# Second image's output accumulated in PSUM by products with a diagonal, and the scan's chunk ends in pairs

### What does this kernel compute?

```python
# _L0_conv_ref: attention of 8 heads over 3 x 3 windows, with projections
def s6_scan(x, A, Bv, Cv, Dv, res_scale):          # x: [N, L, C]
    dr = Dv + res_scale
    def step(h, xt):
        h = h @ A + Bv * xt
        return (h, Cv * h + dr * xt)
    return scan(step, zeros, x over L)
# _L1_conv_ref: s6_scan along every column, every row, the diagonal and the antidiagonal;
# the four results are added at their tokens
x = x + _L0_conv_ref(_gn(x), ...)
x = x + _L1_conv_ref(_gn(x), ...)
```

### What was edited?

The second image's sums leave VectorE, ScalarE and, but for the lines, GpSimd. TensorE forms each output tile of 128 tokens by 96 channels in PSUM, token-major: `own` times the identity, and for each image row the columns' states and the rows' states times a diagonal matrix of C (`c_diag`). Two copies take the tiles out, one on VectorE and one on ScalarE, and two stores write them, 384 bytes per token. The scan of the second image gets A^8: chunk ends 3, 5 and 7 first get their chunk's neighbour (`pairs`), and `both` then takes on two chunk ends per step from one source. The first image's last sum, weighing and line sums move earlier; its transposes stand behind the second scan's products as before.

```diff
+def paired_pieces(chunks, length, groups):
...
+    def pairs(name, c0, c1, *needs):
+        piece(name, [length], slice(c0 + 1, c1, 2), ends, slice(c0, c1 - 1, 2), last, *needs)
+
+    def both(c, *needs):
+        piece(f"both{c}", [length, 2 * length], slice(c, c + 2), ends, slice(c - 1, c), last, *needs)
+
+    def rest(c, need):
+        piece(f"rest{c}", list(range(1, length)), slice(c, c + 1), slice(0, last), slice(c - 1, c), last, need)
+
+    for j in range(1, last):
+        for n in range(len(groups)):
+            inside(n, j)
+    inside(0, last)
+    inside(1, last)
+    pairs("pairs0", 0, 4, f"inside0.{last}", f"inside1.{last}")
+    inside(2, last)
+    rest(1, f"inside0.{last}")
+    both(2, "pairs0")
+    pairs("pairs1", 4, 8, f"inside1.{last}", f"inside2.{last}")
+    rest(2, "pairs0")
+    both(4, "both2", "pairs1")
+    rest(3, "both2")
+    rest(4, "both2")
+    both(6, "both4")
+    for c, need in ((5, "both4"), (6, "both4"), (7, "both6")):
+        rest(c, need)
...
+    y_t = out.rearrange("b (t r) w c -> b (r w) t c", r=P // W)
...
+        DOWN_CHUNKS = [(0, 4), (4, 8)]
+        LINE_CHUNKS = [(0, 3), (3, 6), (6, 8)]
+        TILES = N_TOK // P
+        OWN_AT = {16: (0, 2), 18: (2, 3)}
+        COLUMNS_AT = {13: (0, 2), 16: (2, 3), 18: (3, 4)}
...
+            def open_tiles(u):
+                nc.tensor.matmul(tile(TILES // 2 * u), blank[:, :], blank[:, 0:C], start=True, stop=False)
+
+            def out_own(t0, t1):
+                group = next(n for n, (c0, c1) in enumerate(LINE_CHUNKS) if t1 <= c1)
+                pe.wait_ge(lines_added[1], 2 + 2 * min(group + 1, len(LINE_CHUNKS) - 1))
+                if t1 == TILES:
+                    pe.wait_ge(last_lines, 2)
+                for t in range(t0, t1):
+                    nc.tensor.matmul(tile(t), own[:, 1, P * t:P * t + P], ident[0:C, 0:C], start=False, stop=False)
+
+            def out_columns(c0, c1):
+                pe.wait_ge(scan_add[1], pieces_through(PIECES[1], c1 - 1))
+                for h in range(CHUNK * c0, CHUNK * c1):
+                    part = slice(W * (h % CHUNK), W * (h % CHUNK) + W)
+                    nc.tensor.matmul(tile(h // CHUNK)[part], state[:, 1, h // CHUNK, h % CHUNK, 0:W], c_diag[:, :], start=False, stop=False)
+
+            def out_rows(u):
+                pe.wait_ge(scan_add[1], len(PIECES[1]))
+                for h in range(H // 2 * u, H // 2 * (u + 1)):
+                    part = slice(W * (h % CHUNK), W * (h % CHUNK) + W)
+                    done = nc.tensor.matmul(tile(h // CHUNK)[part], rows(1, 0, W)[:, :, h], c_diag[:, :], start=False, stop=(h >= H // 2 * (u + 1) - CHUNK))
+                done.then_inc(tiles_done, 1)
...
             for p in range(len(PIECES[1])):
                 scan_product(1, p)
+                if p == 4:
+                    pe.wait_ge(scan_add[0], len(PIECES[0]))
+                    open_tiles(1)
+                if p in COLUMNS_AT:
+                    out_columns(*COLUMNS_AT[p])
+                if p in OWN_AT:
+                    out_own(*OWN_AT[p])
             for u in range(2):
-                out_transposes(0, u)
-            keep_busy(12, scan_ps)
-            for u in range(2):
-                out_transposes(1, u)
+                out_transposes(u)
+            out_columns(4, 6)
+            out_own(LINE_CHUNKS[1][0], LINE_CHUNKS[1][1])
+            out_rows(0)
+            out_columns(6, TILES)
+            out_own(LINE_CHUNKS[2][0], TILES)
+            out_rows(1)
...
+            def tiles_copy():
+                act.wait_ge(tiles_done, 2)
+                n = TILES // 2 * C
+                nc.scalar.activation(by_token[:, 1, n:2 * n], OUT_BANKS[1][1][:, 0:n], ACT.Copy).then_inc(tiles_copied[1], 1)
...
+                    scan_sum(0, next(rest))
             for p in range(len(PIECES[1])):
                 scan_sum(1, p)
-                if p == 1:
-                    scan_sum(0, next(rest))
                 if p == 2:
                     gains(1)
-            add_down(1, *DVE_CHUNKS)
-            weigh_lines()
-            add_lines()
-            for u in range(2):
-                finish(u)
+            add_lines(*LINE_CHUNKS[-1])
+            tiles_copy()
...
             pool.wait_ge(guarded2, 2)
             inverse_root(gn2[:, 1, :], rstd2)
             scan_inputs(1)
-            pool.wait_ge(lines_added[0], 2)
-            add_down(0, 0)
             own_lines(1)
...
+            add_lines(0, weighed_lines[:, 0], 0, CHUNKS)
+            pool.wait_ge(own_ready[1], 1)
+            pool.wait_ge(line_terms[1], 2)
+            add_lines(1, direct[:, 1], 0, CHUNKS)
+            finish(0)
+            for n, chunks in enumerate(LINE_CHUNKS[:-1]):
+                pool.wait_ge(lines_added[1], 2 + 2 * n)
+                pool.wait_ge(line_terms[1], 3 + n)
+                add_lines(1, weighed_lines[:, 1], *chunks)
+                if n == 0:
+                    finish(1)
```

More of the change, by code:

```diff
@@ L25, in after, with scan_pieces, piece @@
         eng.wait_ge(semaphore, count)
-def scan_pieces(chunks, length, groups, ends_first):
+def scan_pieces(chunks, length, groups):
     pieces, place, last = [], {}, length - 1
-    def piece(name, powers, c0, c1, j, shift, src_j, *needs):
+    def piece(name, powers, to, steps, source, source_step, *needs):
         place[name] = len(pieces)
-        pieces.append((powers, c0, c1, j, shift, src_j, max([place[n] + 1 for n in needs], default=0)))
+        pieces.append((powers, to, steps, source, source_step, max([place[n] + 1 for n in needs], default=0)))
@@ L37, in inside @@
     def inside(c):
         return f"inside{next(n for n, (c0, c1) in enumerate(groups) if c0 <= c < c1)}.{last}"
-    def end(c, powers):
-        before = inside(0) if c == 1 else f"end{c - 1}"
-        piece(f"end{c}", powers, c, c + 1, length - len(powers), 1, last, before, *([inside(c)] if inside(c) in place else []))
     for j in range(1, length):
         for n, (c0, c1) in enumerate(groups):
-            if ends_first and (j, n) == (last, len(groups) - 1):
-                end(1, [length])
-            piece(f"inside{n}.{j}", [1], c0, c1, j, 0, j - 1, *([f"inside{n}.{j - 1}"] if j > 1 else []))
+            piece(f"inside{n}.{j}", [1], slice(c0, c1), slice(j, j + 1), slice(c0, c1), j - 1, *([f"inside{n}.{j - 1}"] if j > 1 else []))
@@ L51, in scan_pieces @@
     for c in range(1, chunks):
[L52 to L59, removed]
+        piece(f"end{c}", list(range(1, length + 1)), slice(c, c + 1), slice(0, length), slice(c - 1, c), last,
+              inside(0) if c == 1 else f"end{c - 1}", inside(c))
@@ new lines, in scan_pieces, with piece, inside @@
+    return pieces
+def paired_pieces(chunks, length, groups):
+    pieces, place, last = [], {}, length - 1
+    ends = slice(last, length)
+    def piece(name, powers, to, steps, source, source_step, *needs):
+        place[name] = len(pieces)
+        pieces.append((powers, to, steps, source, source_step, max([place[n] + 1 for n in needs], default=0)))
+    def inside(n, j):
+        c0, c1 = groups[n]
+        piece(f"inside{n}.{j}", [1], slice(c0, c1), slice(j, j + 1), slice(c0, c1), j - 1, *([f"inside{n}.{j - 1}"] if j > 1 else []))
+    def pairs(name, c0, c1, *needs):
[21 more added lines that the diff above has]
+        rest(c, need)
+    assert chunks == 8
@@ L60, in scan_pieces @@
     return pieces
 def pieces_through(pieces, chunk):
-    return max(n for n, p in enumerate(pieces) if p[1] <= chunk < p[2]) + 1
+    return max(n for n, p in enumerate(pieces) if p[1].start <= chunk < p[1].stop) + 1
 def conv_attention_scan(nc, ins, out, shape, heads, depth, groups):
@@ L151, in conv_attention_scan @@
         fixed = sb("fixed", [C, N_TOK])
-        powers = sb("powers", [C, 6, C])
+        powers = sb("powers", [C, 8, C])
         made_vecs = sb("made_vecs", [C, 2])
-        A1, T1, A2, T2, A3, A4 = range(6)
-        POWER = {1: A1, 2: A2, 3: A3, 4: A4}
+        A1, T1, A2, T2, A3, A4, T4, A8 = range(8)
+        POWER = {1: A1, 2: A2, 3: A3, 4: A4, 8: A8}
         vecs = sb("vecs", [C, 5])
@@ L192, in conv_attention_scan @@
         direct = sb("direct", [C, 2, 2, H])
-        weighed_lines = sb("weighed_lines", [C, 2, H])
+        weighed_lines = sb("weighed_lines", [C, 2, 2, H])
+        c_diag = sb("c_diag", [C, C])
         own = sb("own", [C, 2, N_TOK])
         weighed = sb("weighed", [C, 2, N_TOK])
-        y_cm = sb("y_cm", [C, 2, NJ, P])
+        y_cm = sb("y_cm", [C, NJ, P])
         score_ps = pb("score_ps", 2)
@@ L201, in conv_attention_scan @@
         SCAN_BANKS = [[scan_ps], [v_ps, score_banks[0], qt_ps, score_banks[1]]]
-        OUT_BANKS = [[job_ps, pt_ps], [qt_ps, op_ps]]
+        OUT_BANKS = [[job_ps, pt_ps], [op_ps, scan_ps]]
         LAST = SLOTS - 1
@@ L267, in conv_attention_scan @@
         own_ready = [sem("own_ready0"), sem("own_ready1")]
[L268 to L271, removed]
```

(177 more changed lines are left out.)

### What did one profiled run look like?

The page is one execution under the profiler, slowest core; times in us unless marked ns, Lnnn a source line. Parts: engine busy times, 40 slices in busy tenths (PEclk is TensorE's granted clock), DMA queues, the critical chain, the costliest instruction groups (busy, mean ns, idle before and its releaser), DMA issues.

```text
span 112.2 us, 3985 instructions; the slowest of 8 cores (111.4 to 112.2 us)
## 1 busy us (share of the span) xinstructions
PE 103.1 (92%) x1613; PEld 84.0 (75%) x1613; DVE 71.9 (64%) x181; ACT 64.8 (58%) x133; POOL 44.6 (40%) x53
## 2 busy tenths in 40 slices
PE   6989999699999979999989999899988999899970
PEld 6978667488788867868967888576966888679960
DVE  0345562456679678666664858887656878966860
ACT  0072978549745636778467668737454326693951
POOL 7008689702030547320312157230323007568840
PEclk9999999999999999999999999999999999999998
DMA  2754000531530025000530044230300000000033
GB/s 70 179 102 132 0 6 2 141 101 44 147 89 10 3 75 138 4 6 0 132 94 21 21 107 121 63 75 21 90 6 0 9 3 0 0 0 9 0 140 140
DMA packets 10164, 6.45 MB, mean 58 GB/s; under 512 B 1337, under 2 KB 9913, under 8 KB 10146
## 3 DMA queue, kind: packets, MB, share of 16 engines
q1 hardware_dynamic: 10002, 6.00, 20.1%
q10 hardware_dynamic: 144, 0.20, 0.6%
HBM read 1.36 MB, written 0.79 MB: 19 GB/s over the span
## 4 chain that ended last, share of the span: by engine, by line
PE 65%; ACT 8%; DVE 6%; DMA 6%; SPq 5%; issue 5%; DVEq 2%; POOL 1%; ACTq 0%
PE v_ps L478 7%; PE op_ps L502 7%; PE qt_ps L467 6%; DMA v_sb<-v_tok 6%; SPq L426 5%; PE score_ps L457 5%; PE pt_ps L615 5%; PE job_ps L547 5%; PE scan_ps L601 4%; PE pt_ps L489 4%; PE score_ps L601 4%; PE op_ps L526 4%; ACT state L792 3%; PE qt_ps L601 2%; PE scan_ps L547 2%
## 5 line engine op out<-in xcount | busy, mean ns | idle before, releaser
L1139 POOL TENSOR_TENSOR probs<-probs,mx 128x480 f32<-128x480 f32 (+1 forms) x17 | 16.0, 943 | 45.1 <-DVE mx L906 45.0
L900 DVE TENSOR_TENSOR probs<-score_ps,fixed_in 128x480 f32<-128x480 f32 (+1 forms) x17 | 10.6, 624 | 9.4 <-PE score_ps L457 9.4
L748 ACT ACTIVATE v_tok<-v_ps 120x512 f32<-120x512 f32 (+1 forms) x12 | 7.2, 599 | 9.7 <-PE v_ps L478 7.1
L478 PE MATMUL v_ps<-weights,xw 99*120 99x256 f32 (+1 forms) x48 | 12.5, 384 | 0.1
L739 ACT ACTIVATE q_sb<-qt_ps 128x256 f32<-128x256 f32 x16 | 6.2, 386 | 10.4 <-PE qt_ps L467 10.3
L502 PE MATMUL op_ps<-v_sb,pt_sb 128*32 128x66 f32 x480 | 10.1, 223 | 1.6 <-issue 1.0
L502 PEld LDWEIGHTS op_ps<-v_sb,pt_sb 128*32 128x32 f32 x480 | 7.7, 108 | 4.9 <-issue 4.2
L467 PE MATMUL qt_ps<-xp,weights 99*128 99x128 f32 x64 | 11.0, 294 | 0.0
L906 DVE TENSOR_REDUCE mx<-probs 128x8 f32<-128x480 f32 (+1 forms) x17 | 10.6, 622 | 0.5
L734 ACT ACTIVATE probs<-probs 128x480 f32<-128x480 f32 (+1 forms) x17 | 9.8, 577 | 1.8 <-POOL probs L1139 1.8
L457 PE MATMUL score_ps<-k_bd,q_sb 64*32 64x120 f32 x512 | 10.6, 270 | 0.1
(11 more groups left out here) (138 smaller groups left out, 211.6 us busy)
## 6 DMA issues: line engine op xcount, KB each, us to landing
v_sb<-v_tok SPq DMA_DIRECT2D x24, 123.8 KB, 2.6
out<-by_token SPq DMA_DIRECT2D x4, 192.0 KB, 1.9
v_sb<-v_tok SPq DMA_DIRECT2D x8, 82.5 KB
by_token<-in_x SPq DMA_DIRECT2D x1, 384.0 KB, 4.5
v_sb<-v_tok SPq DMA_DIRECT2D x8, 41.2 KB
weights<-in_weights SPq DMA_DIRECT2D x1, 297.0 KB
by_token<-in_x ACTq DMA_DIRECT2D x1, 192.0 KB, 3.0
by_token<-in_x SPq DMA_DIRECT2D x1, 192.0 KB, 3.6
```

Of the source, the lines that this page charges most:

```text
L478: done = nc.tensor.matmul(dst, xw[:, g % 2, 2 * pair + t, 0:KC * (r1 - r0)], wv.rearrange("c (j e d) -> c e j d", e=2, d=depth), start=Tru ...
L900: nc.vector.tensor_tensor(by_bank(probs[:, s % 2, heads_of(g), 0:NK], g), scores_of(g), by_bank(mask[:, heads_of(g)], g), ALU.add)\
L1139: nc.gpsimd.tensor_tensor(scores, scores, mx[:, s % 2, heads_of(g)].unsqueeze(2).broadcast_to(list(scores.shape)), ALU.subtract)\
```

### How long did it take before?

| | before |
|---|---|
| median of 3 runs | 113.61 us (113.56 to 114.14) |
| profiled execution, its own time | 113.71 us |
| its span, slowest core | 112.2 us |
| granted TensorE clock, 96 to 110 us | 1.00 |
| busy: TensorE, VectorE, ScalarE, GpSimd | 92%, 64%, 58%, 40% |
| queue of value loads, inputs and outputs (q1) | 10,002 packets, 6.00 MB, 20.1% of 16 engines' span |
| stores of the output | 4 of 192 KB, median 1.9 us from issue to landing |

### What did the forecast say?

The prediction took TensorE to bound the kernel where the change acts. The last copy would end 0.6 us earlier and the store give that back, a sum of about zero: 113.5 us, 8 times in 10 between 112.2 and 115.0.

### Faster or slower?

Slower: a run takes 3.5% more time than it did.

The changed kernel takes 117.92 us (median) beside 113.87 for the kernel before in the same comparison: ratio 1.0346, 95% interval 1.0295 to 1.0397.

The account below looks back on a forecast made before the run.

Parts of the forecast that it names:

- the shorter chain of chunk ends buys nothing: Second image's scan: seven ends take 1.5 us of TensorE, two pairs and three doubles 1.5 us too.
- a narrow product's instruction costs 0.018 us: Second image's output on TensorE: 0.018 us per narrow instruction with 96 columns, 2.3 us for 128 instructions.
- a wide product's instruction costs 0.09 us: Second image's output on TensorE: 8 wide products of two instructions, about 0.09 us each, 1.4 us.
- 1.1 us of the products fall among the scan's pieces: Second image's scan: about 1.1 us of output products land among its pieces, moving its last sum to about 105.4 us.
- the first image's earlier last sum gives 0.4 back: Second image's scan: moving image one's last sum earlier gives back some 0.4 us.
- the products behind the scan and a copy end 0.6 us earlier than before: Behind the scan: transposes of 0.75 us, products of 2.6 and a copy of 0.5 end near 109.0 us, 0.6 earlier.
- the store in rows of 384 bytes costs 0.6 us more: Final store: 512 packets of 384 bytes for 128 of 1,536 take about 1.1 us for 0.5, 0.6 more.
- waits for GpSimd's line terms, slow strided weights and packets at double cost are the danger: Output products and store: waits and strided weights add a microsecond, packets cost double, about 115.0 us; slower 0.34.

### Why was the prediction wrong?

The change made the kernel 3.5% slower, 117.92 us for 113.87, where no clear change was forecast, 113.5 us and at most 115.0. The main cause: it moved a sum of VectorE, ScalarE and GpSimd onto TensorE, which was the bound there, and TensorE's new work is longer than the tail that it replaces. The step that failed is the price of that work: the forecast put the output's products at 3.7 us, 2.3 for the narrow ones and 1.4 for the wide ones, and left out what a change between narrow and wide products costs. They take 6.02 us of the chain, and the first image's transposes, once hidden behind the scan's last sum and the adds, 0.67: 6.69 us. From the last scan product to the last copy there were 4.76 us before (104.41 to 109.17). The difference is 1.93 us, and the stage behind the last copy, with the store's small rows, adds 0.47. The output in PSUM by itself, with the scan's old order and without the stall below, measured 116.14 us for 113.77, ratio 1.0212: 2.4 us.

Point by point:

- *That the shorter chain of chunk ends buys nothing, since TensorE and not the chain sets the scan's pace*: right. The pairs and the eighth power alone took 114.47 us for 114.09. From inputs to last sum the scan took 11.39 us for 11.20, as the first pairs piece waits for one sum more.
- *That a narrow product's instruction costs 0.018 us, 2.3 us for 128*: wrong by 1.3 us, the largest miss. The chain gives 3.57 us, 0.028 each. The instruction itself is near the forecast: sixteen took 0.33 us behind other narrow ones, 0.021 each, and eight more cost 0.17 us behind wide ones, 0.021 again. The attention's groups, where the estimate came from, agree: 32 instructions took 0.60 us in the chain and 16 took 0.37, so 0.014 each at 66 columns, and 0.014 x 96 / 66 is 0.020. At 0.021 the 128 take 2.7 us. The other 0.9 us is, by this estimate, about 0.15 us at each of the six places where narrow products follow wide ones (16 took 0.47 us there for 0.33); the forecast had nothing for them.
- *That a wide product's instruction costs 0.09 us, 1.4 us for 16*: wrong. Sixteen took 2.45 us, 0.15 each. Four behind two of their own kind took 0.45, 0.11 each, which makes 1.8 for 16; the other 0.65 is in the four groups behind narrow products. With the columns' products taken out, three of these became 0.36 us shorter by themselves, though one of them, four instructions, still took 0.56 behind wide products of the scan; why is open. The product of a chunk end took 0.31 us behind narrow products and 0.14 behind wide ones. The Trainium skill, TensorEngine Tiling (Array Packing), section Key Properties, says that changing the tiling mode drains TensorE; the 0.14 us (0.47 for 0.33) and the 0.17 us (0.31 for 0.14) agree, if narrow and wide products count as two modes, which no line of the traces states. No run changed the order of the groups alone.
- *That 1.1 us of the products fall among the scan's pieces and the first image's earlier last sum gives 0.4 back*: wrong on both. It was 2.07 us. Of the 0.4 hardly anything shows: with the scan's old order and without the stall, inputs to last sum took 13.12 us for 11.20, 1.92 more. The reordering also put GpSimd's 512-column add over VectorE's two small instructions for the gains (the factors of `own`): one took 1.00 us for 0.14, and the scan's sums stood behind it. With these instructions two sums earlier the kernel took 117.13 us for 117.92, ratio to before 1.0265 for 1.0346, and inputs to last sum took 13.38 us for 14.18, so the stall cost about 0.8 us. The forecast had no such term.
- *That the products behind the scan and a copy end 0.6 us earlier than before*: wrong. The last copy ended at 113.19 us for 109.66, 3.5 later; the last sum ended 3.65 later, and the stage from there to the last copy shrank by 0.12 only, 4.86 to 4.74.
- *That the store in rows of 384 bytes costs 0.6 us more*: right. The stage behind the last copy grew by 0.47 us, and with rows of 1,536 bytes it went back to the 3 us from the copy's start that it had.
- *That waits for GpSimd's line terms, slow strided weights and packets at double cost are the danger*: the slower side came, but not by these. The chain has no wait from 100.40 us on, and the rows' products, with weights 264 bytes apart, took 0.026 to 0.027 us an instruction, no more than the columns' 0.021 to 0.038.

By ratios, the 3.5% are 2.1 points for the output in PSUM, 0.8 for the stall, and about 0.5 left for the pairs and power rounds (0.4 when alone). In the one profile of each, the second scan's inputs came 0.67 us later than before on the slowest core (92.8 to 93.6 us over the cores before, 93.8 to 94.3 after). The power rounds take 0.34 us more ahead of that (the third 0.51 for 0.34, and a fourth of 0.17), but a kernel without them, the output in PSUM with the scan's old order, had cores at 93.4 to 94.3. How much of the 0.67 is theirs stays open.

### What carries over to other kernels?

When work moves to another engine, first ask which engine the chain runs on at that place: the move pays only if the work costs less there than the tail it replaces, and a hidden job, as the transposes here, becomes visible once its engine has no gap. Price small products from the chain, at their own number of columns, from the difference between a long and a short group, and add a price for each change between narrow and wide ones, here about 0.15 us; keeping the narrow ones together should save that, which no run here tried. After reordering, look for short VectorE instructions that now meet a long GpSimd one.

### What did the runs show of the hardware?

- A VectorE instruction with one element a partition and two inputs in SBUF took 1.00 us while GpSimd added 512 columns, until that ended, and 0.14 without it. Sums with one input in PSUM kept their 0.36 us under such an add. The Trainium skill, SBUF — State Buffer, section "SBUF: two separate sides", describes the lock: a VectorE instruction with two SBUF inputs and a GpSimd instruction that reads SBUF exclude each other for the whole instruction. The 1.00 and the 0.36 us both agree.
- Narrow products, which write 32 partitions: 0.014 us more for each further instruction at 66 columns, 0.021 at 96. A group of sixteen took 0.47 us behind wide products and 0.33 behind narrow ones; the product of a chunk end took 0.31 us behind narrow products and 0.14 behind wide ones.
- Four times as many packets of a quarter of the size, 512 of 384 bytes, made a store of 192 KB land 0.4 to 0.5 us later.
